# Marking a pair's experts earlier, and reordering VectorE and GpSimd around it, in a fused language-model tower

**Trace summary.** How to read it: one execution, slowest core, us unless ns; L and a number is a source line. 1 busy time by engine, 2 the same in 40 slices (tenths; PEclk the granted TensorE clock), 3 DMA queues, 4 the chain that set the end, 5 groups by cost and what they waited for, 6 DMA issues and landing times.

```text
span 360.7 us, 11093 instructions
## 1 busy us (share of the span) xinstructions
PE 326.7 (91%) x3011; PEld 291.4 (81%) x3011; DVE 295.7 (82%) x1133; ACT 244.5 (68%) x744; POOL 209.8 (58%) x379
## 2 busy tenths in 40 slices
PE   7956999999999999999996799999899999999983
PEld 3643788777778777777885699998799999999973
DVE  6747599999997999999996588878888877778986
ACT  1625478888887888888884577766666677667740
POOL 8012052577876677787774647787887455445520
PEclk9995699999999999999998999999999999999997
DMA  6065716011110001111101223333454222226858
GB/s 164 15 205 139 211 50 176 2 34 35 35 37 25 19 28 33 36 36 35 33 29 37 58 53 72 87 75 88 100 118 107 82 64 77 79 78 185 249 167 251
DMA packets 33279, 30.68 MB, mean 85 GB/s; under 512 B 4845, under 2 KB 27464, under 8 KB 33224
## 3 DMA queue, kind: packets, MB, share of 16 engines
q1 hardware_dynamic: 25848, 18.90, 20.5%
q0 software_dynamic: 4224, 9.25, 7.5%
q10 hardware_dynamic: 3152, 1.89, 1.9%
HBM read 16.50 MB, written 13.52 MB: 83 GB/s over the span
## 4 chain that ended last, share of the span: by engine, by line
PE 68%; DVE 14%; issue 9%; POOL 3%; DMA 2%; ACT 2%; SPq 1%; ACTq 0%; DVEq 0%; POOLq 0%
PE ps_out L1686 9%; PE ps_oy L1775 8%; PE ps_v L1775 8%; PE ps_out L1765 7%; PE ps_q L1765 6%; PE ps_oy L1704 5%; PE ps_qT L1674 3%; PE ps_qT L1665 3%; DVE k_prime L1079 2%; PE ps_oy L1695 2%; PE ps_qT L1757 2%; PE ps_k L1765 2%; PE ps_q L1635 2%; POOL y_dram L781 2%; PE ps_k L1635 2%
## 5 line engine op out<-in xcount | busy, mean ns | idle before, releaser
L781 POOL DMA_INDIRECT y_dram<-heads_out,place x68 | 68.4, 1005 | 43.8 <-ACT heads_out L960 34.1
L753 POOL DMA_INDIRECT slots_dram<-rows,row_id x64 | 64.1, 1002 | 17.0 <-issue 16.1
L951 ACT ACTIVATE k_prime<-ps_out,b_T 128x128 f32<-128x128 f32 x105 | 31.0, 365 | 18.5 <-PE ps_out L1765 18.5
L951 ACT ACTIVATE k_prime<-ps_q,b_T 128x128 f32<-128x128 f32 x108 | 31.7, 365 | 15.6 <-PE ps_q L1765 15.6
L1775 PE MATMUL ps_oy<-w_tile,k_prime 128*128 128x128 f32 x288 | 38.5, 277 | 2.7 <-DVE k_prime L1426 1.3
L1775 PE MATMUL ps_v<-w_tile,k_prime 128*128 128x128 f32 x280 | 37.4, 277 | 1.7 <-DVE k_prime L1426 1.0
L1686 PE MATMUL ps_out<-context,qT 128*128 128x130 f32 x256 | 38.7, 296 | 0.3 <-ACT context L875 0.3
L1775 PEld LDWEIGHTS ps_oy<-w_tile,k_prime 128*128 128x128 f32 x288 | 35.0, 192 | 3.6 <-issue 3.6
L1765 PE MATMUL ps_out<-sT,w_tile 128*128 128x128 f32 x280 | 37.1, 275 | 0.0
L1704 PE MATMUL ps_oy<-out_w,oT 128*128 128x136 f32 x256 | 36.5, 285 | 0.0
L1775 PEld LDWEIGHTS ps_v<-w_tile,k_prime 128*128 128x128 f32 x280 | 34.0, 192 | 2.5 <-issue 2.5
(11 more groups left out here) (308 smaller groups left out, 854.1 us busy)
## 6 DMA issues: line engine op xcount, KB each, us to landing
qkv_rows<-slots_dram SPq DMA_DIRECT2D x71, 73.0 KB
y_sum<-y_dram SPq DMA_DIRECT2D x14, 256.0 KB, 3.6
w_all<-in_L_ffn_W SPq DMA_DIRECT2D x1, 2048.0 KB, 14.9
w_all<-in_L_ffn_W SPq DMA_DIRECT2D x8, 256.0 KB, 4.4
out<-h SPq DMA_DIRECT2D x6, 256.0 KB, 4.0
y_dram<-heads_out,place POOLq DMA_INDIRECT x68
y_dram<-y_sum SPq DMA_DIRECT2D x2, 512.0 KB, 6.3
slots_dram<-rows,row_id POOLq DMA_INDIRECT x64, 2.6
```

The source lines that it names most:

```text
L753: nc.gpsimd.indirect_dma_start(slots_dram[:, :], bass.IndirectOffsetOnAxis(row_id[:, place_of(p, a), j, k:k + 1], 0), rows[:, place_of(p, ...
L781: nc.gpsimd.indirect_dma_start(y_dram[:, :], bass.IndirectOffsetOnAxis(place[:, a, :], 0), y[:, a, :], None).then_inc(s_placed[a], 16)
L951: last = nc.scalar.activation(hT[:, a % 2, c, :], ps_up[a % 2][0][:, c * P:c * P + P], ACT.Relu, bias=b1_T[:, bass.ds(experts[0] * FC + c, ...
```

**Starting point.**

| | before |
|---|---|
| median of 3 runs | 362.56 us (361.71 to 362.67) |
| profiled execution, its own time | 362.46 us |
| its span | 360.7 us |
| TensorE matmul busy | 326.7 us (91%) |
| VectorE busy | 295.7 us (82%) |
| ScalarE busy | 244.5 us (68%) |
| GpSimd busy | 209.8 us (58%) |
| chain that ended last, shares of the span | PE 68%, DVE 14%, issue 9%, POOL 3% |

**Computes.**

```python
h = tok_embed(x)                          # position, nesting and segment rows @ W
a = layernorm(h)
q, k, v = split(a @ w_qkv.T)              # 8 heads of 64, chunks of 128 tokens
qp = exp(q*scale @ proj.T - max);  kp = exp(k @ proj.T - max)
out = (qp @ (kp.T @ v)) / (qp @ kp.sum(chunk) + 1e-4)
h = h + out @ w_out.T + b_out
f = layernorm(h)
gates = softmax(f @ Wg + bg)
vals, idx = top_k(gates, 2);  vals = vals / (sum(vals) + 0.01)
y = sum over k of vals[k] * (relu(f @ W1[idx[k]] + b1[idx[k]]) @ W2[idx[k]] + b2[idx[k]])
return h + y
```

**Change tried.**

`choose` and `mark` of pair p-2 move from the even step of p+1 into the odd step of p, among its other work, and `find_top`, `below_top` and `find_top_ids` move from the end of that step to its beginning. In the even step, the row numbers and the one-hot columns are made before the division instead of behind it. On GpSimd, three of a pair's four scatters are issued before the norm scales and the fourth behind them. In the odd step, moments wait for the instructions that they need instead of for all; the mask of the third-last pair is no longer made behind the loop but inside it.

```diff
--- before.py
+++ after.py
@@ -744,9 +744,9 @@
                 pool.wait_ge(s_id, p + 1)
                 pool.wait_ge(s_row_at, p + 1)
                 pool.wait_ge(s_weighed, p + 1)
-                if changed is None:
+                if first == 0 and changed is None:
                     take_wait()
-                else:
+                elif changed is not None:
                     step.wait()
                     change_of(changed, 1 - a)
                 for j, k in [(n // TOP, n % TOP) for n in range(first, last)]:
@@ -758,15 +758,14 @@
             def sequence(p, a, half):
                 if live(p - 3):
                     weigh(p - 3, 1 - a)
-                    if live(p + 2):
-                        scatter(p - 3, 1 - a, changed=p + 2)
-                    else:
-                        scatter(p - 3, 1 - a)
+                    scatter(p - 3, 1 - a, last=3, changed=p + 2 if live(p + 2) else None)
                 elif live(p + 2):
                     change_of(p + 2, a)
                 if p == 1:
                     make_padding()
                 scale(p, a)
+                if live(p - 3):
+                    scatter(p - 3, 1 - a, first=3)
 
             pool.wait_ge(s_gate_w, 16 * GATE_DMAS)
             sequences(sequence)
@@ -1116,7 +1115,7 @@
             def find_top_ids(p):
                 for j in range(2):
                     last = nc.vector.max_index(top_id[:, j, :], top[:, j, :], logits[:, p % 2, j, :])
-                step.add(last)
+                return step.add(last)
 
             def below_top(p):
                 wait(dve, s_exps, p)
@@ -1156,18 +1155,10 @@
             def even(p, a):
                 t = 2 * p
                 more, q_more, choice = live(t + 1, TILES), live(t + 2, TILES), live(p - 3)
-                before_pair = step.count
                 if more:
                     k_found = head_max(t + 1, ps_k, 1, s_k)
-                if choice:
-                    step.until(before_pair)
-                    chose = choose(p - 3)
-                if more:
                     step.until(k_found)
                     subtract_k_max(t + 1, 1)
-                if choice:
-                    step.until(chose)
-                    mark()
                 if q_more:
                     q_found = head_max(t + 2, ps_q, 0, s_q)
                 if choice:
@@ -1178,62 +1169,69 @@
                 if choice:
                     step.until(ranked)
                     move_next_row(p - 3)
+                    located = rows_of_choices()
                 if live(p):
                     inverted = invert(t)
                 if q_more:
                     step.until(q_found)
                     subtract_q_max(t + 2, 0)
-                if live(p):
-                    step.until(inverted)
-                    divide(t, 0)
+                if choice:
+                    step.until(located)
+                    give_rows(p - 3, 1 - a)
                 if p + 2 == HEAD_SEQS:
                     dve.wait_ge(s_row, 2 * 16 * PARTS)
                 if live(p + 2):
                     hot(p + 2)
-                if choice:
-                    located = rows_of_choices()
-                    step.until(located)
-                    give_rows(p - 3, 1 - a)
+                if live(p):
+                    step.until(inverted)
+                    divide(t, 0)
 
             def odd(p, a):
                 t = 2 * p + 1
-                more, q_more = live(t + 1, TILES), live(t + 2, TILES)
+                more, q_more, choice = live(t + 1, TILES), live(t + 2, TILES), live(p - 2)
                 if more:
                     k_found = head_max(t + 1, ps_k, 1, s_k)
+                if choice:
+                    found = find_top(p - 2)
                 if more:
                     step.until(k_found)
                     subtract_k_max(t + 1, 0)
+                if choice:
+                    step.until(found)
+                    below_top(p - 2)
+                    named = find_top_ids(p - 2)
                 if q_more:
                     q_found = head_max(t + 2, ps_q, 0, s_q)
+                if choice:
+                    step.until(named)
+                    chose = choose(p - 2)
                 if live(p + 2):
                     embedding_stats(2 * p + 4)
                 if live(p - 1):
-                    second_stats(p - 1)
+                    second = second_stats(p - 1)
                 if q_more:
                     step.until(q_found)
                     q_found = scale_q_max(t + 2, 1)
+                if choice:
+                    step.until(chose)
+                    mark()
+                if live(p):
+                    inverted = invert(t)
                 if live(p + 2):
                     embedding_stats(2 * p + 5)
-                if live(p):
-                    inverted = invert(t)
                 if q_more:
                     step.until(q_found)
                     subtract_q_max(t + 2, 1)
                 wait(dve, s_norm, p + 1)
-                step.wait()
+                if live(p - 1):
+                    step.until(second)
+                    moments_of(a, stats2, 2, s_mom2)
                 if live(p + 2):
                     dve.wait_ge(s_st, 2 * p + 6)
                     moments_of(a, stats, 0, s_mom)
-                if live(p - 1):
-                    moments_of(a, stats2, 2, s_mom2)
-                if live(p - 2):
-                    found = find_top(p - 2)
                 if live(p):
+                    step.until(inverted)
                     divide(t, 1)
-                if live(p - 2):
-                    step.until(found)
-                    below_top(p - 2)
-                    find_top_ids(p - 2)
 
             def ranks(p, a):
                 read_ranks(p)
@@ -1408,10 +1406,6 @@
             dve.wait_ge(s_row_head, 16 * PARTS)
             early = EarlyTiles(dve, None, group_experts, s_groups)
             sequences(sequence)
-            step.wait()
-            choose(SEQS - 3)
-            step.wait()
-            mark()
 
             dve.wait_ge(s_groups, 1)
             dve.wait_ge(s_ffn_w, 16 * FFN_DMAS)
```

**Estimate beforehand.** The prediction took a loop of mutual waits between TensorE and VectorE around the mask to set the pair's period, neither engine being full. Sum: 362.6 - 5 (ordinary mask waits) - 2.5 (loop's end) = 355.0 us, range 350.5 to 360.0.

**Outcome.** Faster: a run takes 2.9% less time than it did.

| | before | after |
|---|---|---|
| median of 4 runs | 362.62 us (361.71 to 363.72) | 352.95 us (350.88 to 353.32) |
| ratio to before | | 0.9713, 95% interval 0.9661 to 0.9764 |
| span of the profiled execution | 360.7 us | 350.9 us |
| TensorE matmul busy | 326.7 us (91%) | 324.9 us (93%) |
| VectorE busy | 295.7 us (82%) | 293.0 us (83%) |

A forecast was written before the change was run, and what follows sets the result against it.

The forecast's parts named there:

- A pair would come to TensorE's own work: Token loop: without the mask wait, a pair of tiles falls from 10.16 us to 9.66 us, 0.5 us less.
- the 11 ordinary waits: TensorE's waits for the mask before rank products, 6.9 us in all; removing them was to return about 5 us.
- the mark being half a pair earlier: Mask marked mid odd step, about half a pair before TensorE wants it, so TensorE's wait for it should vanish.
- VectorE's waits: Token loop: most of VectorE's 9.2 us wait for TensorE's out product was to vanish along with the mask wait.
- the later division: Even step: division behind row numbers and one-hots; output transposes should not wait for it much.
- The norm scales ahead of the fourth scatter: GpSimd makes norm scales earlier; the forecast left any gain from this at nothing.
- The end of the loop: The mask now precedes VectorE's early tile list, so TensorE's last long mask wait shrinks; counted as 2.5 us.
- The 3.2 us wait: TensorE's twelfth mask wait, behind VectorE's early tile list, with eight matmuls then taking 1.94 us instead of 1.00.
- the key maxima: At the loop's end, the early tile list still delays the last of these, so only 2.5 us was counted.
- The way to a slower kernel: Later query and division writes make TensorE wait 0.7 us more in each of 12 pairs, about 365 us; slower 0.06.

**Why the prediction was near in its sum, and where its steps missed.**

The main cause of the outcome: TensorE and VectorE waited for one another once in every pair, around the mask of the chosen experts, and the change broke that loop. Before, a pair took 10.17 us, and TensorE stood 10.1 us in all in front of the rank products; after, a pair takes 9.59 us, and these waits are gone. With the choice of experts and the odd step's order put back and all else of the change kept, TensorE waited 10.2 us for the mask again, a pair took 10.17 us again, and the time was that of before (362.27 us, ratio 0.9991, 0.9955 to 1.0027).

- **A pair would come to TensorE's own work.** The forecast read 9.57 us of work from TensorE's busy share and assumed 9.66 us for a pair, so 5 us for the 11 ordinary waits (0.5 us in each of 11 pairs is 5.5). The mechanism was right and the term too small: the traces show 6.7 us up to the twelfth rank product (6.05 in 11 pairs and 0.64 before them). A pair came to 9.59 us, with nearly nothing on top of TensorE's work, which is 9.55 us a pair where TensorE still stood idle in between (47.76 us in five pairs of the kernel before). That TensorE is now busy for all of 30 us shows less: with the choice moved alone its share was full as well, at 9.75 us a pair.
- **What in the move did it.** The forecast put it down to the mark being half a pair earlier; in the trace it is 3.2 us before the rank product, a third of a pair. In the loop it is enough that finding the top two left VectorE's stretch before the mark: with choosing and marking alone put back into the even step, a pair took the same 9.59 us, and TensorE's matmuls waited for the mask only once. VectorE's stretch from the second embedding statistics to the mask was 3.07 us there and 3.68 with the whole choice put back; 0.56 of the 0.61 us were the finding, so the odd step's own new order did little.
- **VectorE's waits.** The forecast said that most of VectorE's wait for the out product would go with the mask wait. This step failed: 9.2 us became 6.3 us. It was the wait for the embedding product that left the list. VectorE is the engine with less work in a pair (9.35 us against 9.57), so it has to stand somewhere once TensorE is full.
- **The even step's new order.** The forecast only asked whether the later division would hurt, and it hardly does (TensorE waits for divided rows once, 0.5 us). It missed that the order helps: with the choice moved alone a pair took 9.75 us, with the late fourth scatter added 9.77, with the even step's order added 9.53. Multiplying out the row numbers moved in front of the reciprocal, into time in which VectorE stood idle for the out product (0.45 us), and its dependent reduction no longer follows directly. That took 0.21 us out of a second loop, from the out product over VectorE to the first embedding statistics and back to TensorE's second embedding product. VectorE's stretch in it is 4.37 us in pairs of 9.77 and 4.13 us in pairs of 9.53, and in the kernel after the two pairs with 4.30 us took 9.70: the rest of a pair is 5.40 us each time. So the second loop is read from the traces, pair by pair; no run lengthened or shortened it by itself. The order without the move, together with the late fourth scatter, gave nothing.
- **The norm scales ahead of the fourth scatter** were left at nothing, and they gave nothing that a period shows. With the late fourth scatter added to the moved choice, VectorE's wait for them (0.25 us a pair) went, and the pair stayed at 9.75 to 9.77 us, since VectorE then waited longer for the out product (2.7 us from 120 to 180 us, where it had been 0.5).
- **The end of the loop.** The forecast counted 2.5 us. The 3.2 us wait did go, but 1.7 us came back in the next stretch: between the twelfth and the fourteenth rank product the kernel after took 25.31 us instead of 26.78, 1.5 us less. The ranks are read by VectorE behind the early tile list as well, and TensorE's transposes waited 1.82 us for that; the forecast had named the key maxima as what the list would delay. What the end is worth stays open, though: a second trace of the kernel before took 29.83 us for the same two distances, with a longer spell of half clock, and with the choice moved alone the clock stayed full there. In the trace of the kernel after, eight matmuls still ran at half clock, some instructions later than before.
- **The start.** 2.5 us of the 9.8 us between the two spans lie ahead of the first choice, where TensorE's clock rose from half to full (1.2 to 2.4 GHz) between 36 and 38 us in one trace and between 42 and 44 us in the other. The forecast had no such term, and no run shows that the change brings it: the kernel before itself needed 12.38 us for the stretch around the rise, from the first to the third context product, in one execution and 9.87 us in another. Without it, and with 0.84 us that the expert tiles took longer (not explained here), the loop and its end give 362.6 - 6.7 - 1.5 + 0.8 = 355.2 us, beside the forecast's 355.0. That closeness is luck: a term that was 1.7 us too small stands against one that was 1.0 us too large and 0.8 us that nobody forecast. The trace with the choice put back rose early too, and its span is 358.8 us, 7.9 more than after the change. The measured median is 352.95, 9.7 us less than before; how much of the 2 us between is the luck of four executions stays open.
- **The way to a slower kernel.** The forecast's case for it was a wait of TensorE longer by 0.7 us in each of 12 pairs, and it put the time at about 365 us; by its own terms, 8.4 us more and 2.5 us less, it is about 368. No wait of TensorE in each pair came in the place of the mask's.

The Trainium skill, on the page TensorE: Matmul & The Clock Gate, section Part 1: The HAM clock gate, states that the window in which the clock's activity is judged runs freely and isn't set back when a kernel starts, so that the moment of the rise differs between executions, by about 500 ns either way. The traces agree that it differs, but by more: the same instructions of TensorE, at the same times to within 0.02 us from 28 to 35.4 us, met the rise some 6 us apart, and the measurement decides.

**What to carry to other kernels.**

A wait that returns in every round of a loop of engines is worth the distance between the loop's period and the busiest engine's own work in a round; read both before moving anything. Take out of the waiting engine's stretch whatever that stretch doesn't need, and put it where that engine stands idle: here the finding of the top two and one small product did that, and the second of them was worth nothing before the larger loop was broken. A full busy share of TensorE doesn't yet say that the round can't be shorter. Cut two traces at the same instructions before explaining the whole difference, since a part of it may lie ahead of the change, and look at a second execution of the same kernel before trusting a stretch in which the clock moves.

**What the runs showed of the hardware.**

- TensorE's clock makes executions of one kernel differ here: with the kernel before, a late rise cost 2.5 us in one trace (12.38 against 9.87 us for the same stretch), and longer spells of half clock at the loop's end cost 3.0 us in another (17.13 against 14.09 us). Its executions lie between 360.18 and 366.10 us, with mean granted clocks from 0.958 to 0.980. For a difference of a few tenths of a per cent, the distances inside the trace say more than the medians of four executions.
- An instruction of VectorE that waits for the result of the one just ahead started 0.03 us after that one's record ended (the reduction that makes the row numbers, at 128.14 behind 127.93 + 0.18 in the kernel with the choice moved and the late fourth scatter). The same reduction started 0.08 us ahead of the end of the instruction in front of it where its forerunner lay further back (125.46 behind 124.83 + 0.71 in the kernel after). The Trainium skill, on the page VectorE: DVE Perf Modes, section The DRAIN you can't avoid, states that the next instruction doesn't start until the pipe is empty, that one which isn't held back starts earlier, and that in a chain of eight copies a semaphore cost nothing extra. Here the wait on the instruction just ahead cost about 0.11 us, and the measurement decides: small dependent pairs are worth splitting.
